# Waiting for every eight gathers in the first layer's graph attention

### What is the reference?

```python
h = (x_flat @ W_gat).reshape(M, HEADS, NUM_EXPERTS)
a_src = (h * att_src).sum(-1)
a_dst = (h * att_dst).sum(-1)
e = leaky_relu(a_src[src] + a_dst[dst], negative_slope=0.2)
e_max = segment_max(e, dst, num_segments=M)
ee = exp(e - e_max[dst])
denom = segment_sum(ee, dst, num_segments=M)
alpha = ee / (denom[dst] + 1e-16)
msg = h[src] * alpha[:, :, None]
agg = segment_sum(msg, dst, num_segments=M)
...
for ei in range(NUM_EXPERTS):
    hh = gelu(x @ W1[ei] + b1[ei])
    out = out + g[..., None] * (hh @ W2[ei] + b2[ei])
```

### What was edited?

Within a block of 16, GpSimd now waits before its ninth gather until the block's first eight have landed, and after the sixteenth, save in the last block, until all sixteen have. So at most eight gathers are under way at a time, where up to 32 could be before. The gathers, their order and their data stay.

```diff
                         if t >= 2:
                             pool.wait_ge(rows[t % 2], 16 * BC * (t // 2))
                         for c in range(t * BC, (t + 1) * BC):
+                            done = 16 * (t // 2 * BC + c % BC)
+                            if c % BC == BC // 2:
+                                pool.wait_ge(rows[t % 2], done)
                             pool.indirect_dma_start(out=G[:, c, 0:HF + H], out_offset=None, in_=m.gat_src,
                                                     in_offset=bass.IndirectOffsetOnAxis(ap=ed.other[:, c:c + 1], axis=0)
                                                     ).then_inc(rows[t % 2], 16)
+                        if t + 1 < nb - by.BLOCKS:
+                            pool.wait_ge(rows[t % 2], 16 * BC * (t // 2 + 1))
```

### What did one profiled run look like?

One profiled execution on the slowest core, in us unless ns is written; L12 is line 12 of the kernel. 1 busy time (PEld: TensorE's weight loads), 2 busy tenths in 40 slices (PEclk: granted clock), 3 DMA queues, 4 the chain that ended last, 5 costly groups with the idle time before them and its releaser, 6 DMA issues. The chain is left out here.

```text
span 3661.3 us, 46432 instructions
## 1 busy us (share of the span) xinstructions
PE 2373.9 (65%) x15554; PEld 1874.2 (51%) x15554; DVE 1761.6 (48%) x3878; ACT 1372.4 (37%) x3349; POOL 1552.1 (42%) x1506
## 2 busy tenths in 40 slices
PE   6776675443010012898999425777777666999998
PEld 5552445342000001777867324555565554699997
DVE  7549679941000001788788675555555456011112
ACT  3438268520000000233368242265555443134433
POOL 0452465657777774000000116356566522634441
PEclk9879887756555555999999657887777778999999
DMA  2220233023111110122222524245455421444534
GB/s 77 87 69 0 59 68 52 1 45 78 11 8 8 10 7 7 58 61 64 75 54 75 134 37 112 77 160 179 150 170 165 143 95 35 138 149 171 211 121 116
DMA packets 183710, 305.54 MB, mean 83 GB/s; under 512 B 87972, under 2 KB 139818, under 8 KB 172802
## 3 DMA queue, kind: packets, MB, share of 16 engines
q1 hardware_dynamic: 109312, 173.36, 16.2%
q0 software_dynamic: 74224, 130.05, 13.2%
HBM read 267.62 MB, written 107.85 MB: 103 GB/s over the span
## 5 line engine op out<-in xcount | busy, mean ns | idle before, releaser
L4095 POOL DMA_INDIRECT he_buf<-wh_dram,s_other x392 | 383.8, 979 | 280.0 <-issue 107.5
L2479 POOL DMA_INDIRECT ge_near<-gat_src,s_other x432 | 441.5, 1022 | 137.7 <-issue 137.7
L1027 POOL DMA_INDIRECT pl_table<-s_key,s_other x272 | 297.8, 1095 | 233.1 <-DMA pl_table<-s_key,s_other 138.0
L2866 ACT ACTIVATE arena<-bank,arena 128x250 f32<-128x250 f32 (+1 forms) x208 | 83.7, 454 | 797.6 <-DMA XN<-s_a_dram 537.6
L2858 PE MATMUL bank<-arena 128*125 128x256 f32 x800 | 213.8, 408 | 151.4 <-issue 132.2
L1607 DVE TENSOR_TENSOR XN<-arena,row 128x2048 f16<-128x2048 f16 x50 | 61.0, 1221 | 500.2 <-remote 429.8
L2174 POOL IOTA gj_node<- 128x125 f32 x1 | 0.2, 245 | 651.4 <-POOLq L74 651.4
L2847 PE MATMUL bank<-XT,arena 128*128 128x250 f32 (+1 forms) x832 | 205.4, 385 | 90.8 <-issue 73.9
L3402 ACT ACTIVATE x_hT<-bank,x_w 128x128 f32<-128x128 f32 x448 | 164.4, 367 | 262.6 <-PE bank L3339 227.8
L2858 PEld LDWEIGHTS bank<-arena 128*125 128x125 f32 x800 | 156.1, 200 | 193.7 <-issue 141.9
L1762 PE MATMUL bank<-arena,XN 128*128 128x32 f16 x400 | 34.2, 180 | 321.3 <-issue 321.3
(11 more groups left out here) (802 smaller groups left out, 6191.8 us busy)
## 6 DMA issues: line engine op xcount, KB each, us to landing
he_result<-he_buf SPq DMA_DIRECT2D x24, 2080.0 KB
XN<-s_a_dram SPq DMA_DIRECT2D x57, 512.0 KB
x_y<-arena SPq DMA_DIRECT2D x48, 224.0 KB
x_x<-zero SPq DMA_DIRECT2D x1, 7196.0 KB, 46.9
x_xs<-x_x SPq DMA_DIRECT2D x56, 128.5 KB
ge_near<-gat_src,s_other POOLq DMA_INDIRECT x432
he_buf<-wh_dram,s_other POOLq DMA_INDIRECT x392
arena<-x_y SPq DMA_DIRECT2D x2, 2800.0 KB
```

What stands on the lines that cost most here:

```text
L1027: pool.indirect_dma_start(out=self.table, out_offset=bass.IndirectOffsetOnAxis(ap=self.goal[:, c:c + 1], axis=0), in_=self.val[:, c:c + 1] ...
L2479: pool.indirect_dma_start(out=G[:, c, 0:HF + H], out_offset=None, in_=m.gat_src, in_offset=bass.IndirectOffsetOnAxis(ap=ed.other[:, c:c + ...
L2866: last = act.activation(self.hT[:, q % 2 * self.FC + f, 0:n], self.m.ps[2 + i][:, f % 2 * self.CT * P:f % 2 * self.CT * P + n], ACT.Gelu, ...
L4095: pool.indirect_dma_start(out=buf[j][:, c, 0:HF + H], out_offset=None, in_=m.wh_dram, in_offset=bass.IndirectOffsetOnAxis(ap=ed.other[:, t ...
```

### How long did it take before?

| what | value |
|---|---|
| timed median of 3 runs (lowest, highest) | 2874.51 us (2873.71, 2874.54) |
| span of the profiled execution (no other time of it is on record) | 3661.3 us |
| TensorE matmul busy, of the span | 2373.9 us (65%) |
| the gathers, L2479: first and last start | 847.8 and 1426.7 us |
| one gather: shortest, median, longest | 950, 955, 1797 ns |
| the last gathers: from start to start | about 1.25 us |
| the gathers in mid-stretch, at 1400 us: from start to start | 1.40 us |

### What was predicted before the run?

The prediction took the dense experts' tiles, about 690 us for 100, to bound the stretch, with the gathers a side job. Waits would mostly eat slack, adding 0 to 10 us to the timed 2874.5: forecast 2875 us, range 2850 to 2900.

### Faster or slower?

The kernel now needs 3.1% more time.

| | median us (lowest to highest) | ratio to before (95% interval) |
|---|---|---|
| before, beside the change | 2874.11 (2864.10 to 2874.54) | |
| with the change | 2959.03 (2956.12 to 2965.43) | 1.0307 (1.0289 to 1.0325) |

The change costs 3.07%, 83 to 93 us of 2874.11, and the time lies outside the forecast range of 2850 to 2900 us. The profiled execution after has a span of 2963.7 us, close to its timed 2965.43 us: this trace may be read as the timed kernel, which the one of before, 3661.3 us long, may not.

A forecast was written before the change was run, and what follows sets the result against it.

The forecast's parts named there:

- the slack: Before the third part's scores: asked for near 645 us, their 400 gathers ready after 536 us, some 100 us early.
- The price of a wait: At GpSimd's added waits, 50 by the third part's scores: a landing each, about 2 us.
- The estimate of 0 to 10 us on the path: Waits beside the dense experts mostly eat the gathers' spare time, leaving 0 to 10 us on the path.
- The strongest way to slower: Third part's scores: waits cost 3 us each, 400 gathers need 686 us, scores 40 us late, end near 2915; slower 0.28.
- The reading of the disturbed profile: Gathers beside experts: the profile lost about 535 us there, which the timed runs did not lose, or little.
- real stall: Gathers beside experts: part of the stall is in timed runs, pauses give back 60 us, making 2815 us; faster 0.28.

### Why was the prediction wrong?

**The main cause.** The added waits made the 400th gather late, and VectorE stood still for it. VectorE takes the attention's scores in four parts; the third needs the first 400 gathers, and VectorE runs the experts' output and the sort as well, so these stop with it. With the change GpSimd waited 133.8 us in 52 pauses for its own gathers, and VectorE waited 87.9 us at the third part's scores and 101.9 us in all. A kernel with 52 waits, each for the burst of eight before the one just issued, which had had eight gathers' time to land, started its first gather at 771.1 us and lost nothing (ratio 0.9998). A kernel with no pause between gathers, whose first one started only at 895.3 us, lost as much as the change did (1.0312 against 1.0307). The profiled span with the change is 103.8 us above that of the kernel that lost nothing, nearly all of it VectorE's 101.9 us.

**The sum of the 87.9 us.** In the kernel that waits one burst behind, the 400th gather had landed 572.9 us after the first one began; with the change 675.6 us after, 102.7 us later. VectorE asked for the third part's scores 584.8 and 587.7 us after the first gather. So 102.7, less the slack of 11.9, less 2.9 that VectorE itself came later, gives 87.9 us. The 102.7 us are explained by the pauses: the 48 ahead of the 400th gather are 126.2 us, of which 0.30 us each would have stood there anyway, 14.4 us in all, and some 9 us came back because 56 gathers ran quicker while VectorE waited.

**The step that failed: the slack.** The prediction had the third part's scores asked for at 645 us, their 400 gathers ready after 536 us, and so some 100 us for the waits to eat. With the gathers running freely, in the kernel that waits one burst behind, it was about 11.9 us, and both ends were off. The scores come 585 us after the first gather: up to them 93 tiles take 600 us in the changed kernel (6.5 us each, where 6.9 were taken), and two or three of these tiles are done before the first gather. The 400 gathers take 573 us with the last landing, 1.43 us each, where 1.34 were taken. Both rates had been read from the disturbed profile where the other side was all but absent: the gathers in a stretch in which the experts stood still, and the experts after the gathers had ended. A difference of two rates needs both from a stretch in which they run together.

**The price of a wait was nearly right.** About 2 us each was forecast. 133.8 us over 52 pauses is 2.57 us, of which 0.30 us would have stood there anyway, so 2.27 us. Most are 1.6 to 1.8 us; the three longest were 12.7, 7.6 and 6.8 us. The estimate of 0 to 10 us on the path failed through the slack alone: 50 such waits are about 113 us, and against 12 us of slack that is on the path by nearly all of it.

The Trainium skill, page "DMA: Bandwidth & Descriptors", section "Anatomy of one DMA — SWDGE (gpsimd) path", puts a fixed cost of about 2.0 us on a DMA issued by GpSimd, most of it the confirmation that the last byte has landed. The trace agrees in size: after the eighth gather's instruction ends, the usual pause is 1.6 to 1.8 us.

**The strongest way to slower named the mechanism and halved its size.** In it each wait costs 3 us, 400 gathers are ready after 686 us, the scores come 40 us late and the kernel ends near 2915 us. Ready after 675.6 us is close, but by luck: 536 us for the gathers and 150 us for the waits, where about 573 and 103 us were measured. The scores were asked for at 588 and not at 645 us, so they came 88 us late.

**The reading of the disturbed profile was right in its result.** In the profile of before the experts all but stop beside the gathers, and the prediction held that the 535 us lost there were not in the timed runs. Four other kernels with these gathers (started late; paused at the ends of the blocks only; paused in the first seven blocks only; with the waits one burst behind) have profiled spans of 2859.9 to 2956.6 us and no such stretch. So there was no real stall for the pauses to relieve, and no gain to set against their cost. That VectorE idled there behind the counting matmuls (L1762) is not shown: that profile puts those 398.4 us, in nine waits, down to "remote". In the kernel paused at the ends of the blocks only, nine waits of the same operation end with those matmuls, and they are 5.4 us.

### What carries over to other kernels?

A stream that is off the critical path can take only as much added wait as it has slack at its next deadline, and it keeps what it lost long before: with the waits in the first seven blocks only, the pauses ended some 390 us before the deadline, and 23.3 us of their 33.2 us were paid there. Read that slack from a trace in which both sides run together, as "when was the last needed piece there" against "when was it asked for". To limit the requests under way, wait for an earlier burst and not for the one just issued: 52 such waits, with at most 16 gathers under way, were free here; 53 of the other kind, with at most eight, cost 3%.

### What did the runs show of the hardware that was not expected?

**A gather takes longer beside some of VectorE's instructions.** The gathers of the changed kernel before VectorE's long wait, and those within it, where VectorE ran nothing (busy, mean of one | idle before):

```profile
L2482 POOL DMA_INDIRECT ge_near<-gat_src,s_other x344 | 384.1, 1117 | 201.7 <-DMA ge_near<-gat_src,s_other 109.1 <-issue 92.7
```

```profile
L2482 POOL DMA_INDIRECT ge_near<-gat_src,s_other x56 | 53.5, 956 | 32.4 <-DMA ge_near<-gat_src,s_other 17.2 <-issue 15.3
```

1117 ns against 956 ns: over 400 gathers 64 us, several times the slack. TensorE and ScalarE also stood through most of the second stretch, so these two rows alone don't name VectorE as the cause. The trace of the kernel that waits one burst behind tells them apart, for TensorE goes on there: 18 gathers overlap no VectorE instruction and took 961 ns on average, though TensorE was busy through all of them and ScalarE for over 30% of the time in ten. 33 overlap a TENSOR_TENSOR of the sort that reads one input from PSUM (L1673) and took 955 ns; 73 overlap one that reads both from SBUF (L1607) and took 1348 ns. So the lengthening goes with VectorE's instruction and with which one it is; no run took one of them away by itself. It also softens a lateness: while VectorE waits, the gathers run at their quickest, 1.26 us from start to start.

The Trainium skill, page "SBUF — State Buffer", section "Who interferes with whom", says that a VectorE instruction with two inputs in SBUF contends with a GpSimd instruction that reads SBUF. The trace agrees: L1607 has two such inputs, L1673 has one, and the gathers read their indices in SBUF. The same section tells of a test in which tensor_tensor did not stall a DMA; for the issue of these gathers the 1348 ns decide.

**The stall of the profiled execution of before.** In it the counting matmuls stood 654.5 us in 271 gaps that end in "issue"; the same matmuls in the kernel that waits one burst behind:

```profile
L1762 PE MATMUL bank<-arena,XN x400: 176/176/190, 773.5 to 831.5; 128*128 128x32 f16 x134
its engine sat idle before it (us, times) until:
  DVE arena L1611: 1.6, 2
```

The profiled span of before was 787 us over the timed median, while each of the five later profiles has a span 2 us under its own timed value. What held the engines in that one execution stays open. The pauses of the change did not cure it: the kernel that waits one burst behind has next to none and doesn't show it, and the 24 timed executions of the kernel before ran 2860.66 to 2874.54 us.
